# Column blocks 0 to 5 of the last adjacency product moved into the neighbour search, and the norm products on 32-row groups

## The chip, the cores and the metric

The kernel runs on one core of a Trainium2 chip. A core has TensorE (PE in the profile; PEld is its weight load), VectorE (DVE), ScalarE (ACT), GpSimd (POOL), and SyncE (SP), which here only issues transfers. SBUF holds tiles of 128 partitions, PSUM takes what TensorE writes, DRAM is reached by DMA. The metric is the device time of one execution in microseconds; lower is better.

## The reference, cut to what matters

N is 8192 nodes, 128 features, and `adj` is a dense 8192 x 8192 float32 matrix. Two graph layers follow each other:

```python
x = layernorm(x + relu((inv_deg[:, None] * A_prime @ x) @ W.T + b))      # layer 0, A_prime from adj
z = leaky_relu(lap_mul(A, x) @ W1 + b1)                                   # layer 1, first product with A
d2 = sq[:, None] + sq[None, :] - 2.0 * (z @ z.T)
S = exp(-sqrt(maximum(d2, 0) + 1e-10) / 2), kept at the 4 best of each row
out = lap_mul(S + A, x) @ W2 + b2                                         # second product with A
x = layernorm(x + out)
```

`lap_mul(A, x)` is `d * (A @ (d * x))` with `d = rowsum(A) ** -0.5`. In the last one `d` needs the four best neighbours of the row, so `v3 = d * x` of a row exists only when the search has done that row.

## The kernel before

The matrix is cut into 16 x 16 chunks of 512 x 512 (`IB`, `NB = 16`), a chunk into two steps `g` of 256 columns. The list `chunks` holds (phase, row block b, column block c) in the order of the work, and every engine runs its own program through it, held together by semaphores.

- Phase 0, 256 chunks: `adj` is read, transposed on TensorE, split by ScalarE into `a_hi` (rounded to fp32r) and by VectorE into `a_lo` (the rest), multiplied in three products (`hi*hi`, `lo*hi`, `hi*lo`: 6 matmuls of 512 columns a step), and the transposed chunk is stored in `at_dram`. GpSimd folds rows for the row sums.
- Phase 1, 136 chunks: the rest of the second product, from `at_dram`.
- The search: for each of 64 row tiles `i` (128 rows), TensorE makes 8 slots `c` of 1024 scores in PSUM, 6 matmuls (`products`, L927 to L929) and 2 more that add the norms (`norms`, L934); ScalarE copies each slot to the buffer `scw[i % 2]` (L548); VectorE reads the 8192 scores of a row twice, `max` (L779) and `max_index` (L781). GpSimd turns the 8 values into weights and the new `d` (`weigh`), ScalarE scales `x1` by it, SyncE stores the tile of `v3`.
- Phase 2, 256 chunks: `sc[0]` is filled with all of `v3`, split into `v_hi`, `v_lo`, and all 16 x 16 chunks are loaded from `at_dram` (1 MB each, three buffers `a_nat`), split (ACT L449, DVE L592) and multiplied. GpSimd gathers the four neighbours of each row (L433), VectorE adds them up with their weights (`weighted`, L736 and L739) into `term`, TensorE adds `term` to the sum, ScalarE saves a finished row block (`save_u`, L460), TensorE projects it, VectorE makes the epilogue.

The search works on `scw`, `v_hi` and `v_lo` (there as `z`), `t_ps`. Before, phase 2 begins after it: VectorE's program has the searches of all 64 rows ahead of the first `a_lo` of phase 2, and the norm products take their 0/1 weights from `a_hi[0]` and `a_hi[1]`.

Of the kernel before, what the change touches and what calls it, by code (L numbers as in the profile page):

```python
# [5 lines left out]
STORED = "all"  # L6


def bass_adj_resnorm_d2(nc: bass.Bass, x: bass.AP, adj: bass.AP, t0: bass.AP, alpha: bass.AP,
                        w0: bass.AP, b0: bass.AP, w1: bass.AP, b1: bass.AP, w2: bass.AP, b2: bass.AP,  # L10
                        out: bass.AP):

# [27 lines left out]
    def is_stored(b, c):  # L40
        return STORED == "all" or (STORED == "upper" and c >= b)

# [47 lines left out]
    at_dram = nc.dram_tensor("at_scratch", (NB * NB, P, TI, IB), f32, kind="Internal").ap() if STORED != "none" else None  # L90
# [9 lines left out]
    with ctx:  # L100
# [20 lines left out]
        res = sc[1][:, 4 * GOTS:4 * GOTS + 4, :]  # L121

# [3 lines left out]
        a_t = [sb(f"a_t{s}", [P, 2, IB], f32) for s in range(ATS)]  # L126
        fold = [sb(f"fold{s}", [P, TI, IB // 2], f32) for s in range(2)]
# [44 lines left out]
        tr_done, hi_done, lo_done, mm_done = sem("tr_done"), sem("hi_done"), sem("lo_done"), sem("mm_done")  # L172
        at_done, at_out = sem("at_done"), [sem(f"at_out{s}") for s in range(ATS)]
# [16 lines left out]

        block = ctx.enter_context(nc.Block())

        @block.sync
        def _(sp):
            def load_a(k):
                phase, b, c = chunks[k]
                if k >= SLOTS:
                    old = k - SLOTS
                    if natural[old]:
                        sp.wait_ge(tr_done, trs[2 * old + 2])  # L200
                        if chunks[old][0] == 0:
# [93 lines left out]
            sp.dma_start(sq_rows[0:2 * NB, :].bitcast(f32), sq_dram.rearrange("h (b n) -> (h b) n", n=IB)).then_inc(sq_in, 16)  # L295
# [45 lines left out]
            for k in range(CH1, len(chunks)):  # L341
                if k + SLOTS < len(chunks):
                    load_a(k + SLOTS)
                for b in range(NB):
                    if START2[b] + 8 == 2 * k:
                        load_res(b + 1)
                    if START2[b] + 22 == 2 * k:
                        save_out(b)
# [4 lines left out]
        def _(pool):  # L353
# [51 lines left out]
            def weigh(i):  # L405
# [10 lines left out]
                nc.gpsimd.tensor_tensor(dist[s], dist[s], half, ALU.pow).then_inc(weigh_ops, 1)  # L416
                pool.wait_ge(exp_done, i + 1)
# [3 lines left out]

            for i in range(NT):
                weigh(i)
            for s in range(2):
                pool.wait_ge(v3_out[s], 16 * (NT // 2))
            for b in range(NB):
                for t in range(TI):
                    n = b * TI + t
                    if b > 0 and t == TI - 1:
                        find_rstd(ep2, E2 * (b - 1) + 14, NB + b - 1)  # L430
                    wait(pool, s_done, K * (n - GOTS + 1))
                    for k in range(K):
                        pool.indirect_dma_start(  # L433
# [563 lines left out]
```

## Time and profile before

| what | value |
|---|---|
| device time, 3 runs | median 4194.52 us (4193.87 to 4200.35) |
| profiled execution, device time | 4204.03 us |
| its span, first to last instruction | 4202.2 us |
| mean granted TensorE clock (share of 2.4 GHz) | 0.972 |
| busy over the span | PE 90%, PEld 72%, DVE 78%, ACT 58%, POOL 28% |
| DMA | 1009.84 MB, mean 240 GB/s |

Busy shares are averages over phases with different limits. A matmul's duration in the trace (0.39 us at 512 columns) is longer than the distance to the next one's start, since they are pipelined: rates are read from starts.

### The profile page before, as it was taken

How to read it: one execution, taken by the hardware profiler on the slowest of the kernel's cores; microseconds unless marked ns; L12 is line 12 of the kernel's file. 1: busy time of each engine (PE TensorE's matmuls, PEld its weight loads, DVE VectorE, ACT ScalarE, POOL GpSimd, SP SyncE). 2: the span in 40 equal slices, each digit the busy share in tenths (PEclk: the TensorE clock that was granted, in tenths of full speed). 3: DMA queues.
4: the chain of work that ended last, by engine and by line, in shares of the span. 5: the costliest groups of instructions: out<-in, count | busy, mean ns of one | idle time of the engine just before them, and what ended most of it. 6: DMA issues, size and time to landing. Idle time of an engine off the chain costs nothing.

```text
span 4202.2 us, 48537 instructions
## 1 busy us (share of the span) xinstructions
PE 3790.0 (90%) x18114; PEld 3029.1 (72%) x18114; DVE 3295.1 (78%) x2851; ACT 2435.0 (58%) x2802; POOL 1166.1 (28%) x1056
## 2 busy tenths in 40 slices
PE   6788888899999999999999888988888599999998
PEld 5666777777888888867777677777777466766766
DVE  5666666666665665688888999999999888888887
ACT  5656665555555555567765444444454366666665
POOL 3333333333333333200001111111111243333442
PEclk8999999999999999999999999999999899999999
DMA  9999999999999999989980000000000299999997
GB/s 306 325 324 325 326 325 321 319 325 311 318 320 320 311 308 303 306 323 340 340 320 7 8 8 8 8 8 8 8 8 8 85 339 353 356 351 345 354 351 283
DMA packets 335754, 1009.84 MB, mean 240 GB/s; under 512 B 26624, under 2 KB 76672, under 8 KB 285344
## 3 DMA queue, kind: packets, MB, share of 16 engines
q1 hardware_dynamic: 327328, 989.95, 69.1%
q0 software_dynamic: 8192, 16.79, 1.1%
q8 instruction: 145, 2.38, 0.2%
q14 instruction: 89, 0.73, 0.1%
HBM read 721.62 MB, written 285.02 MB: 240 GB/s over the span
## 4 chain that ended last, share of the span: by engine, by line
DVE 34%; PE 30%; DMA 22%; issue 7%; ACT 6%; POOL 1%; SPq 1%; ACTq 0%; DVEq 0%; POOLq 0%
DVE rparts L779 13%; DMA at_scratch<-a_t 11%; DMA a_nat<-at_scratch 11%; DVE rparts L781 9%; DVE a_lo L592 9%; PE t_ps L820 7%; PE acc L834 5%; PE acc L836 5%; PE acc L835 5%; ACT a_hi L449 4%; PE x_ps L844 2%; PE x_ps L842 2%; PE x_ps L843 2%; ACT a_t L455 1%; POOL fold L365 1%
## 5 line engine op out<-in xcount | busy, mean ns | idle before, releaser
L834 PE MATMUL acc<-a_hi,v_hi 128*128 128x512 f32 x2592 | 1114.9, 430 | 98.3 <-DVE a_lo L592 65.2
L592 DVE TENSOR_TENSOR a_lo<-t_ps,a_hi 128x1024 fp32r<-128x1024 f32 x512 | 626.3, 1224 | 676.0 <-ACT a_hi L449 674.5
L592 DVE TENSOR_TENSOR a_lo<-a_nat,a_hi 128x1024 fp32r<-128x1024 f32 x784 | 949.0, 1221 | 182.4 <-ACT a_hi L449 175.9
L449 ACT ACTIVATE a_hi<-a_nat 128x1024 fp32r<-128x1024 f32 x784 | 817.9, 1058 | 424.2 <-DMA a_nat<-at_scratch 258.8
L836 PE MATMUL acc<-a_lo,v_hi 128*128 128x512 f32 x2592 | 1031.9, 398 | 0.0
L835 PE MATMUL acc<-a_hi,v_lo 128*128 128x512 f32 x2592 | 1028.7, 397 | 0.0
L455 ACT ACTIVATE a_t<-t_ps 128x1024 f32<-128x1024 f32 x512 | 526.2, 1028 | 706.3 <-DMA at_scratch<-a_t 493.9
L365 POOL TENSOR_TENSOR fold<-a_nat 128x1024 f32<-128x1024 f32 x256 | 616.8, 2409 | 1096.6 <-DVE rparts L598 1083.6
L548 ACT ACTIVATE sc<-t_ps 128x1024 f32<-128x1024 f32 x512 | 519.4, 1027 | 563.6 <-PE t_ps L934 368.0
L834 PEld LDWEIGHTS acc<-a_hi,v_hi 128*128 128x128 f32 x2592 | 496.3, 191 | 322.2 <-DVE a_lo L592 142.4
L820 PE MATMUL t_ps<-consts,a_nat 128*128 128x128 f32 x4096 | 552.9, 280 | 172.5 <-DVE a_lo L592 100.8
L820 PEld LDWEIGHTS t_ps<-consts,a_nat 128*128 128x128 f32 x4096 | 485.8, 144 | 268.3 <-issue 212.2
L836 PEld LDWEIGHTS acc<-a_lo,v_hi 128*128 128x128 f32 x2592 | 494.9, 191 | 113.1
L779 DVE MAX8 rparts<-sc 128x8 f32<-128x8192 f32 x64 | 555.2, 8675 | 19.3 <-ACT sc L548 19.3
L781 DVE FIND_INDEX8 rparts<-rparts,sc 128x8 uint32<-128x8192 f32 x64 | 555.8, 8685 | 0.0
L835 PEld LDWEIGHTS acc<-a_hi,v_lo 128*128 128x128 f32 x2592 | 498.9, 192 | 66.7
L927 PE MATMUL t_ps<-v_hi 128*128 128x512 f32 x1024 | 418.3, 409 | 125.0 <-ACT sc L548 124.2
L449 ACT ACTIVATE a_hi<-t_ps 128x1024 fp32r<-128x1024 f32 x512 | 524.7, 1025 | 0.0
L929 PE MATMUL t_ps<-v_hi,v_lo 128*128 128x512 f32 x1024 | 411.3, 402 | 0.0
L928 PE MATMUL t_ps<-v_lo,v_hi 128*128 128x512 f32 x1024 | 411.1, 401 | 0.0
L927 PEld LDWEIGHTS t_ps<-v_hi 128*128 128x128 f32 x1024 | 199.5, 195 | 191.8 <-ACT sc L548 150.4
L934 PE MATMUL t_ps<-a_lo,a_hi 128*128 128x512 f32 x1024 | 323.8, 398 | 0.0
(84 smaller groups left out, 3073.0 us busy)
## 6 DMA issues: line engine op xcount, KB each, us to landing
a_nat<-at_scratch SPq DMA_DIRECT2D x392, 1024.0 KB, 5.3
a_nat<-in_adj_dram SPq DMA_DIRECT2D x256, 1024.0 KB, 8.6
at_scratch<-a_t SPq DMA_DIRECT2D x512, 512.0 KB, 8.2
term<-in_x_dram SPq DMA_DIRECT2D x16, 256.0 KB, 9.1
x_scratch<-y SPq DMA_DIRECT2D x16, 256.0 KB, 9.8
term<-x_scratch SPq DMA_DIRECT2D x64, 64.0 KB, 1.8
v_scratch<-term SPq DMA_DIRECT2D x64, 64.0 KB, 1.5
sc<-x_scratch SPq DMA_DIRECT2D x16, 256.0 KB, 5.5
```

Of the source, the lines that this page charges most:

```text
L365: nc.gpsimd.tensor_tensor(fold[k % 2][:, :, :], a_nat[k % SLOTS][:, :, 0:IB // 2], a_nat[k % SLOTS][:, :, IB // 2:IB], ALU.add).then_inc(f ...
L449: nc.scalar.activation(a_hi[g % SPLITS][:, :, :], src, ACT.Copy).then_inc(hi_done, 1)
L455: nc.scalar.activation(a_t[n % ATS][:, :, :], t_ps[trs[g] % 2][:, :, :], ACT.Copy).then_inc(at_done, 1)
L548: nc.scalar.activation(scw[i % 2][:, c * JW:(c + 1) * JW], t_ps[c % 2][:, :, :].rearrange("p a n -> p (a n)"), ACT.Copy).then_inc(sc_done, 1)
L592: nc.vector.tensor_tensor(a_lo[g % SPLITS][:, :, :], src, a_hi[g % SPLITS][:, :, :], ALU.subtract).then_inc(lo_done, 1)
L779: nc.vector.max(m8[s], scw[s]).then_inc(topk, 1)
L781: nc.vector.max_index(i8[s], m8[s], scw[s]).then_inc(topk, 1)
L820: done = nc.tensor.transpose(t_ps[n % 2][:, jj, t * P:(t + 1) * P], a_nat[k % SLOTS][:, t, col:col + P], ident)
L834: nc.tensor.matmul(into[:, :], hi[:, j, :], a, start=start, stop=False)
L835: nc.tensor.matmul(into[:, :], lo[:, j, :], a, start=False, stop=False)
L836: done = nc.tensor.matmul(into[:, :], hi[:, j, :], r, start=False, stop=stop)
L927: nc.tensor.matmul(o, zi_hi, hi, start=True, stop=False)
```

## The change

The chunks of phase 2 are divided. Column blocks 0 to 5 of all 16 row blocks (96 of the 256 chunks, 192 steps) become phases 3, 4 and 5 (column groups `[0]`, `[1, 2]`, `[3, 4, 5]`) and are multiplied between the score slots of rows 7 to 61 of the search, one step about every 2.28 slots (192 steps over 438 slots). The other 160 chunks (10 in a row block) remain in phase 2. For the moved steps GpSimd makes `a_lo` instead of VectorE, also for the first six steps of what remains; `a_hi`/`a_lo` 0 and 1 are their two buffers. `v3` of the 24 row tiles needed is split as it is made (`ve_hi` by ScalarE, `ve_lo` by GpSimd). The sum of each (group, row block) is a run, 48 in all: ScalarE copies it from PSUM, from run 16 on GpSimd adds the stored sum of the groups before (`add_part`), SyncE stores it in `u2_dram`. In phase 2 VectorE adds that stored sum when a row block is finished, in place of ScalarE's copy.

The norm product of a slot was two matmuls over all 128 partitions, of which 32 held data. Now the four rows that a block needs lie in one of four 32-row groups (`tile_position=(at, 0)`, `at` = 0 or 32, then 64 or 96), and the two matmuls of a slot use neighbouring groups. This takes one half of `a_hi[2]` for the weights, and eight small transfers instead of one for `sq_rows`.

```diff
@@ -50,10 +47,14 @@
-    chunks += [(2, b, c) for b in range(NB) for c in range(NB)]
-    G0, G1, G2 = 2 * NB * NB, 2 * CH1, 2 * len(chunks)
-    natural = [phase == 0 or not is_stored(b, c) for phase, b, c in chunks]
-    kept = [phase == 0 and is_stored(b, c) for phase, b, c in chunks]
+    EARLY = [[0], [1, 2], [3, 4, 5]]
+    LATE = list(range(6, NB))
+    chunks += [(3 + n, b, c) for n, cols in enumerate(EARLY) for b in range(NB) for c in cols]
+    CHE = len(chunks)
+    chunks += [(2, b, c) for b in range(NB) for c in LATE]
+    G0, G1, GE, G2 = 2 * NB * NB, 2 * CH1, 2 * CHE, 2 * len(chunks)
+    natural = [phase == 0 for phase, b, c in chunks]
...
-    AT2 = [2, 3, 4, 5, 6, 7, 8, 9, 10, 11, 12, 13, 14, 15, 18, 19, 20, 21]
-    SUM2 = [2 + 7 * (m // K) + m % K for m in range(TI * K)]
-    TERM_AT = 2 * NB - 2
+    AT2 = [3, 3, 4, 4, 5, 6, 7, 7, 8, 8, 9, 9, 10, 10, 14, 14, 15, 15]
...
+    FROM, SPAN = 7 * JC, 438
+    early_at = {}
+    for g in range(G1, GE):
+        early_at.setdefault(divmod(FROM + (g - G1) * SPAN // (GE - G1), JC), []).append(g)
+    RUNS = [(3 + n, b) for n in range(len(EARLY)) for b in range(NB)]
+    VES = 5
...
+        split_of.append(g % SPLITS if g < G1 else (g - G1) % 2 if g < GE else (g - GE) % SPLITS)
...
+    POOL_LATE = 6
+    on_pool = [G1 <= g < GE + POOL_LATE for g in range(G2)]
...
+    V_POOL = 3
...
-        PB = NB // 2
-        picks = [a_hi[h][:, :, :].rearrange("p a (b n) -> p (a b) n", n=P) for h in range(2)]
-        sq_hi, sq_lo = a_lo[0][:, 0, 0:P], a_lo[0][:, 0, P:2 * P]
-        sq_rows = a_lo[1][:, 0, :]
+        part = y[:, :, :].rearrange("p t n -> p (t n)")
+
+        RG = 4
+        picks = a_hi[2][:, 0, :].rearrange("p (b n) -> p b n", n=P)
+        sq_rows = a_lo[2][:, 0, :]
+        sq_hi, sq_lo = a_lo[2][:, 1, 0:P], a_lo[2][:, 1, P:2 * P]
...
+            for h in range(2):
+                of_block = sq_dram[h, :].rearrange("(q r n) -> r q n", r=RG, n=IB)
+                for r in range(RG):
+                    at = 32 * r + 4 * h
+                    sp.dma_start(sq_rows[at:at + 4, :].bitcast(f32), of_block[r]).then_inc(sq_in, 16)
...
+            def after_early(g):
+                if g % 2 == 1:
+                    load_a(g // 2 + SLOTS)
+                r = RUNS.index(chunks[g // 2][:2])
+                if g == first[RUNS[r]] + 1 and r > 0:
+                    save_ue(r - 1)
+                    if r >= NB:
+                        load_ue(r)
...
+            load_a(CHE + SLOTS)
+            save_v3_tile(NT - 2)
+            load_a(CHE + SLOTS + 1)
+            load_a(CHE + SLOTS + 2)
+            save_v3_tile(NT - 1)
...
+            def evac_lo(g):
+                pool.wait_ge(hi_done, g + 1)
+                nc.gpsimd.tensor_tensor(a_lo[split_of[g]][:, :, :], a_nat[g // 2 % SLOTS][:, 2 * (g % 2):2 * (g % 2) + 2, :],
+                                        a_hi[split_of[g]][:, :, :], ALU.subtract).then_inc(lop_done, 1)
...
+            def add_part(r):
+                pool.wait_ge(ue_saved, r + 1)
+                pool.wait_ge(ue_in, 16 * (r - NB + 1))
+                nc.gpsimd.tensor_tensor(u_sb[:, :], u_sb[:, :], part, ALU.add).then_inc(ue_added, 1)
...
+            for n in range(V_POOL):
+                evac_lo(GE + 2 * n)
+                evac_lo(GE + 2 * n + 1)
+                split_v2(n)
+                if n == 1:
+                    weigh_b(NT - 2)
+            weigh_a(NT - 1)
+            weigh_b(NT - 1)
...
+                nc.scalar.activation(ve_hi[c % VES][:, i % TI, :], x1_t[i % 2], ACT.Copy,
+                                     scale=d_all[:, i:i + 1]).then_inc(vehi_done, 1)
...
+                    for g in early_at.get((i, c), []):
+                        if g + 2 < GE:
+                            evac_hi(g + 2)
+                        r = RUNS.index(chunks[g // 2][:2])
+                        if r > 0 and g == first[RUNS[r]]:
+                            save_ue(r - 1)
...
+            def add_part(b):
+                dve.wait_ge(mm_done, last[2, b] + 1)
+                wait(dve, h_done, 2 * NB + b)
+                dve.wait_ge(part_in, 16 * (b + 1))
+                nc.vector.tensor_tensor(u_sb[:, :], acc[b % 2][:, :], part2, ALU.add).then_inc(u2_added, 1)
...
-            evac_lo(G1)
-            evac_lo(G1 + 1)
-            split_v2(0)
-            for g in range(G1, G2):
-                if g < G1 + 2 * NB and g % 2 == 0 and (g - G1) // 2 + 1 < NB:
-                    split_v2((g - G1) // 2 + 1)
-                if g + 2 < G2:
+            for g in range(GE, G2):
+                n = (g - GE) // 2 + 1
+                if g % 2 == 0 and V_POOL <= n < len(LATE):
+                    split_v2(n)
+                if GE + POOL_LATE <= g + 2 < G2:
                     evac_lo(g + 2)
                 for b in range(NB - 1):
+                    if START2[b] + 1 == g:
+                        add_part(b)
                     for n in range(E2):
                         if START2[b] + AT2[n] == g:
                             epilogue2(b, n)
-                b = (g - G1) // (2 * NB)
+                b = (g - GE) // (2 * len(LATE))
                 for m in range(TI * K):
-                    at = SUM2[m] if b > 0 else 8 + 6 * (m // K) + m % K // 2
-                    if first[2, b] + at == g:
+                    if first[2, b] + (1 if b > 0 else 2) + m == g:
                         weighted(b, m)
...
-                    done = nc.tensor.matmul(t_ps[c % 2][:, h, :], picks[n // PB][:, n % PB, :], sq_rows, start=False, stop=True)
+                    at = 32 * (n % RG)
+                    done = nc.tensor.matmul(t_ps[c % 2][:, h, :], picks[at:at + 32, n // RG, :], sq_rows[at:at + 32, :],
+                                            start=False, stop=True, tile_position=(at, 0))
                 done.then_inc(gr_done, 1)
+
+            def early(g):
+                phase, b, c = chunks[g // 2]
+                r = RUNS.index((phase, b))
+                if g == first[phase, b]:
+                    wait(pe, ue_saved, r - 1)
+                    if b == 0:
+                        pe.wait_ge(velo_done, TI * (max(EARLY[phase - 3]) + 1))
+                multiply(g)
...
                     products(i, c)
                     norms(c)
+                    for g in early_at.get((i, c), []):
+                        early(g)
```

TensorE in the search. Before, one slot after the other: two norm matmuls (L934), six products (L927 to L929), and so on.

```order
L934 MATMUL t_ps<-a_lo,a_hi 128x512 x2
L927 MATMUL t_ps<-v_hi 128x512
L928 MATMUL t_ps<-v_lo,v_hi 128x512
L929 MATMUL t_ps<-v_hi,v_lo 128x512
L927 MATMUL t_ps<-v_hi 128x512
L928 MATMUL t_ps<-v_lo,v_hi 128x512
L929 MATMUL t_ps<-v_hi,v_lo 128x512
L934 MATMUL t_ps<-a_lo,a_hi 128x512 x2
L927 MATMUL t_ps<-v_hi 128x512
```

Now, at a slot that has an early step (L1009 to L1011 are `multiply`, L1102 to L1104 the products, L1110 the norms on row groups):

```order
L1110 MATMUL t_ps<-a_lo,a_hi 128x512 x2
L1009 MATMUL acc<-a_hi,ve_hi 128x512
L1010 MATMUL acc<-a_hi,ve_lo 128x512
L1011 MATMUL acc<-a_lo,ve_hi 128x512
L1009 MATMUL acc<-a_hi,ve_hi 128x512
L1010 MATMUL acc<-a_hi,ve_lo 128x512
L1011 MATMUL acc<-a_lo,ve_hi 128x512
L1102 MATMUL t_ps<-v_hi 128x512
L1103 MATMUL t_ps<-v_lo,v_hi 128x512
L1104 MATMUL t_ps<-v_hi,v_lo 128x512
L1102 MATMUL t_ps<-v_hi 128x512
```

Six matmuls of a moved step stand between one slot's norms and the next slot's products, at 192 of the 512 slots; the two norm matmuls stand between full-array ones at each slot.

GpSimd at the end of the search. Before (L418, L420: the end of `weigh` of row 62; then `weigh` of row 63; L433: gathers):

```order
L418 TENSOR_TENSOR rparts<-rparts,rsum 128x1
L420 TENSOR_TENSOR d_all<-rparts,small 128x1
L408 COPY u_sb<-rparts 128x4
L409 TENSOR_SCALAR rparts<-rparts 128x4
L411 TENSOR_TENSOR rparts<-rparts,sq_all 128x4
L414 TENSOR_SCALAR rparts<-rparts 128x4
L416 TENSOR_TENSOR rparts<-rparts 128x4
L418 TENSOR_TENSOR rparts<-rparts,rsum 128x1
L420 TENSOR_TENSOR d_all<-rparts,small 128x1
L433 DMA sc<-v_scratch,u_sb 128x128 x28
L375 TENSOR_SCALAR small<-aggr 128x4
```

Now (L515: `a_lo` of a step, L533: `v_lo` of a column block, L509 and L511: the end of `weigh` of row 62):

```order
L515 TENSOR_TENSOR a_lo<-a_nat,a_hi 128x1024 x2
L533 TENSOR_TENSOR v_lo<-sc,v_hi 128x512
L515 TENSOR_TENSOR a_lo<-a_nat,a_hi 128x1024 x2
L533 TENSOR_TENSOR v_lo<-sc,v_hi 128x512
L509 TENSOR_TENSOR rparts<-rparts,rsum 128x1
L511 TENSOR_TENSOR d_all<-rparts,small 128x1
L515 TENSOR_TENSOR a_lo<-a_nat,a_hi 128x1024 x2
L533 TENSOR_TENSOR v_lo<-sc,v_hi 128x512
L496 COPY u_sb<-rparts 128x4
```

Six `a_lo` and three `v_lo` of phase 2 now stand on GpSimd between the two last rows' weighing, ahead of that of row 63 and so ahead of every gather.

VectorE after the last search. Before (L781 the last `max_index`; L592 `a_lo`, L607 `v_lo`):

```order
L781 MAX_INDEX rparts<-rparts,sc 128x8
L592 TENSOR_TENSOR a_lo<-a_nat,a_hi 128x1024 x2
L607 TENSOR_TENSOR v_lo<-sc,v_hi 128x512 x2
L592 TENSOR_TENSOR a_lo<-a_nat,a_hi 128x1024 x2
L607 TENSOR_TENSOR v_lo<-sc,v_hi 128x512
L592 TENSOR_TENSOR a_lo<-a_nat,a_hi 128x1024 x2
L607 TENSOR_TENSOR v_lo<-sc,v_hi 128x512
L592 TENSOR_TENSOR a_lo<-a_nat,a_hi 128x1024 x2
L607 TENSOR_TENSOR v_lo<-sc,v_hi 128x512
```

Now (L911 and L914: `weighted`, which read what GpSimd gathered; L759 `a_lo`, L775 `v_lo`):

```order
L956 MAX_INDEX rparts<-rparts,sc 128x8
L911 TENSOR_SCALAR term<-sc,u_sb 128x128
L914 SCALAR_TENSOR_TENSOR term<-sc,u_sb,term 128x128
L775 TENSOR_TENSOR v_lo<-sc,v_hi 128x512
L759 TENSOR_TENSOR a_lo<-a_nat,a_hi 128x1024
L914 SCALAR_TENSOR_TENSOR term<-sc,u_sb,term 128x128
L759 TENSOR_TENSOR a_lo<-a_nat,a_hi 128x1024
```

The first two steps of adding up neighbours now stand directly behind the last search, ahead of VectorE's first `a_lo`; before, eleven `a_lo` stood ahead of them.

## Rows read from the trace of the kernel before

**Rows 1.** The page's costliest groups: busy us, mean ns of one, idle before.

```profile
L365 POOL TENSOR_TENSOR fold<-a_nat 128x1024 f32<-128x1024 f32 x256 | 616.8, 2409 | 1096.6 <-DVE rparts L598 1083.6
...
L779 DVE MAX8 rparts<-sc 128x8 f32<-128x8192 f32 x64 | 555.2, 8675 | 19.3 <-ACT sc L548 19.3
L781 DVE FIND_INDEX8 rparts<-rparts,sc 128x8 uint32<-128x8192 f32 x64 | 555.8, 8685 | 0.0
```

**Rows 2.** Busy time by stretch, the search and 13 row blocks of phase 2.

```profile
core 0: us, PE busy (x) PEld busy (x) DVE busy (x) ACT busy (x) POOL busy (x), PEclk, DMA share, GB/s
2222.00:3335.00 1113.00, 966.89 (x4027) 776.87 (x4025) 1110.80 (x193) 544.74 (x698) 165.14 (x442) 0.96 0.04 11
...
3457.00:4137.00 680.00, 646.41 (x2706) 472.57 (x2705) 586.62 (x845) 440.19 (x431) 269.91 (x234) 1.00 0.94 352
```

**Rows 3.** Timeline of row tiles in the search: start us, us, what, [idle before].

```profile
2691.40 8.67 DVE L779 MAX8 rparts<-sc 128x8 f32<-128x8192 f32 x1
...
2701.18 0.41 PEld L934 LDWEIGHTS t_ps<-a_lo,a_hi 128*128 128x128 f32 x2
2701.41 0.62 PE L934 MATMUL t_ps<-a_lo,a_hi 128*128 128x512 f32 x2
...
2702.54 0.39 PE L927 MATMUL t_ps<-v_hi 128*128 128x512 f32 x1
...
2703.22 0.62 PE L934 MATMUL t_ps<-a_lo,a_hi 128*128 128x512 f32 x2
...
2708.79 8.68 DVE L779 MAX8 rparts<-sc 128x8 f32<-128x8192 f32 x1
2708.94 0.19 POOL L408 COPY u_sb<-rparts 128x4 uint32<-128x4 uint32 x1 [10.21 <-DVE rparts L781]
...
2710.04 0.80 PE L927 MATMUL t_ps<-v_hi 128*128 128x512 f32 x1 [2.58 <-ACT sc L548]
...
2712.77 1.06 PE L934 MATMUL t_ps<-a_lo,a_hi 128*128 128x512 f32 x2
```

**Rows 4.** Waits in the stretch 2300 to 3300: total us, times, longest.

```profile
PE t_ps L927 <- ACT sc L548: 113.2, 56, 2.6
```

**Rows 5.** ScalarE's copies of finished row blocks in phase 2.

```profile
L460 ACT ACTIVATE u_sb<-acc x16: 576/597/604, 3404.6 to 4188.9; 128x512 f32<-128x512 f32 x16
```

**Rows 6.** Waits in phase 2, 3450 to 4100.

```profile
ACT a_hi L449 <- DMA a_nat<-at_scratch: 161.8, 155, 3.0
PEld acc L834 <- DVE a_lo L592: 105.5, 240, 1.9
```

**Rows 7.** Transfers of 3457 to 4137 (13 row blocks).

```profile
DMA packets 50377, 239.16 MB, mean 352 GB/s; under 512 B 7065, under 2 KB 20377, under 8 KB 23702
```

**Rows 8.** Groups by line, VectorE's `a_lo` in 3480 to 4120.

```profile
L592 DVE TENSOR_TENSOR a_lo<-a_nat,a_hi 128x1024 fp32r<-128x1024 f32 x393 | 475.8, 1220 | 84.4 <-ACT a_hi L449 82.5
```

**Rows 9.** Timelines of DVE, POOL and SP from the last search into phase 2.

```profile
3326.22 8.68 DVE L781 FIND_INDEX8 rparts<-rparts,sc 128x8 uint32<-128x8192 f32 x1
3334.82 2.34 DVE L592 TENSOR_TENSOR a_lo<-a_nat,a_hi 128x1024 fp32r<-128x1024 f32 x2
...
3357.89 2.36 DVE L592 TENSOR_TENSOR a_lo<-a_nat,a_hi 128x1024 fp32r<-128x1024 f32 x2 [9.05 <-ACT a_hi L449]
...
3317.58 0.19 POOL L408 COPY u_sb<-rparts 128x4 uint32<-128x4 uint32 x1 [10.23 <-DVE rparts L781]
...
3320.39 0.56 POOL L420 TENSOR_TENSOR d_all<-rparts,small 128x1 f32<-128x1 f32 x1
3334.97 1.11 POOL L408 COPY u_sb<-rparts 128x4 uint32<-128x4 uint32 x1 [14.02 <-DVE rparts L781]
...
3343.40 0.55 POOL L420 TENSOR_TENSOR d_all<-rparts,small 128x1 f32<-128x1 f32 x1
3346.81 1.42 POOL L433 DMA_INDIRECT sc<-v_scratch,u_sb  x1 [2.86 <-DMA v_scratch<-term]
...
3352.46 0.94 POOL L433 DMA_INDIRECT sc<-v_scratch,u_sb  x1 [0.30 <-issue]
```

**Rows 10.** Timelines: the start of the search (SP, DVE), and two `a_hi` on ACT.

```profile
2204.55 0.35 SPq L295 DMA_DIRECT2D a_lo<-sq_scratch  x1
...
2221.86 8.70 DVE L779 MAX8 rparts<-sc 128x8 f32<-128x8192 f32 x1 [19.25 <-ACT sc L548]
...
3321.29 1.99 ACT L449 ACTIVATE a_hi<-a_nat 128x1024 fp32r<-128x1024 f32 x2
```

More of the change, by code:

```diff
@@ L37, in bass_adj_resnorm_d2 @@
     LAG = 5
-    def is_stored(b, c):
-        return STORED == "all" or (STORED == "upper" and c >= b)
     def order0(b):
@@ L328, in _, with load_part2 @@
             load_v3(XP - 1)
+            def load_part2(b):
+                wait(sp, u2_added, b)
+                if b == 0:
+                    sp.wait_ge(ue_out, 16 * len(RUNS))
+                sp.dma_start(part2, u2_dram[b]).then_inc(part_in, 16)
             def load_res(b):
@@ L340, in _ @@
             load_res(0)
-            for k in range(CH1, len(chunks)):
-                if k + SLOTS < len(chunks):
+            load_part2(0)
+            for k in range(CHE, len(chunks)):
+                if CHE + 3 <= k and k + SLOTS < len(chunks):
                     load_a(k + SLOTS)
-                for b in range(NB):
+                for b in range(NB - 1):
+                    if START2[b] + 4 == 2 * k:
+                        load_part2(b + 1)
                     if START2[b] + 8 == 2 * k:
                         load_res(b + 1)
-                    if START2[b] + 22 == 2 * k:
+                    if START2[b] + 16 == 2 * k:
                         save_out(b)
@@ new lines, in _ @@
+            evac_lo(G1)
+            evac_lo(G1 + 1)
+            for i in range(NT):
+                for c in range(JC):
+                    if c == 0 and i >= 2:
+                        weigh_a(i - 2)
+                    if c == 1 and 0 <= i - 3 < LATE[0] * TI:
+                        split_ve(i - 3)
+                    if c == 5 and i >= 2:
+                        weigh_b(i - 2)
+                    for g in early_at.get((i, c), []):
+                        if g + 2 < GE:
+                            evac_lo(g + 2)
+                        r = RUNS.index(chunks[g // 2][:2])
+                        if r > NB and g == first[RUNS[r]]:
+                            add_part(r - 1)
@@ L424, in _, with gather @@
+            add_part(len(RUNS) - 1)
+            weigh_a(NT - 2)
+            for n in range(V_POOL):
[6 more added lines that the diff above has]
+            weigh_b(NT - 1)
             for s in range(2):
                 pool.wait_ge(v3_out[s], 16 * (NT // 2))
+            def gather(n):
+                wait(pool, s_done, K * (n - GOTS + 1))
+                for k in range(K):
+                    pool.indirect_dma_start(
+                        out=got[n % GOTS][:, k, :], out_offset=None, in_=v3_dram[:, :],
+                        in_offset=bass.IndirectOffsetOnAxis(ap=idx[:, n, k:k + 1], axis=0)).then_inc(got_in[n % GOTS], 16)
@@ L426, in _ @@
             for b in range(NB):
                 for t in range(TI):
[L428 to L433, printed above, removed]
-                            out=got[n % GOTS][:, k, :], out_offset=None, in_=v3_dram[:, :],
-                            in_offset=bass.IndirectOffsetOnAxis(ap=idx[:, n, k:k + 1], axis=0)).then_inc(got_in[n % GOTS], 16)
+                    if b > 1 and t == 2:
+                        find_rstd(ep2, E2 * (b - 2) + 14, NB + b - 2)
@@ L436, in _ @@
+                    gather(b * TI + t)
+            find_rstd(ep2, E2 * (NB - 2) + 14, 2 * NB - 2)
             find_rstd(ep2, E2 * (NB - 1) + 14, 2 * NB - 1)
@@ L441, in evac_hi @@
                 k = g // 2
-                wait(act, mm_done, g + 1 - SPLITS)
+                if split_old[g] is not None:
+                    act.wait_ge(mm_done, split_old[g] + 1)
                 if natural[k]:
@@ L549, in evac_scores, with save_ue @@
                                      t_ps[c % 2][:, :, :].rearrange("p a n -> p (a n)"), ACT.Copy).then_inc(sc_done, 1)
+            def save_ue(r):
+                act.wait_ge(mm_done, last[RUNS[r]] + 1)
+                act.wait_ge(h_done, 2 * NB)
+                wait(act, ue_out, 16 * r)
+                nc.scalar.activation(u_sb[:, :], acc[r % 2][:, :], ACT.Copy).then_inc(ue_saved, 1)
+            evac_hi(G1)
+            evac_hi(G1 + 1)
             act.wait_ge(sqt_done, 1)
             nc.scalar.activation(sq_hi, h_ps[:, 0, :], ACT.Copy, scale=-0.5).then_inc(sqh_done, 1)
+            act.wait_ge(rs_done, NB * NB)
             for i in range(NT):
```

193 lines of the change are left out of this document (129 added, 64 removed).

## The prediction

> **What bounds the kernel now.** I read the page's costliest groups first, then busy time by stretch, then the timeline of single row tiles, and the waits last. The reader should see two regimes. In the search VectorE is busy 1110.8 of 1113 us [rows 2] with 64 pairs of passes of 8.68 us [rows 1]; one row tile starts 17.39 us after the other (2691.40, 2708.79) [rows 3]. DMA stands still there (share 0.04). TensorE does a slot of eight matmuls in 1.81 us (2701.41 to 2703.22) [rows 3], 0.2265 us each, so 14.5 us a row; then it waits for VectorE to free a score buffer: 56 times in 1000 us [rows 4], and after such a wait the two norm matmuls take 1.06 instead of 0.62 us [rows 3], which is the 1.2 GHz level in place of 2.4 (granted clock 0.96 over the search [rows 2]). These stalls cost nothing today, since VectorE sets the pace.
>
> In phase 2 a row block of 16 chunks takes (4188.9 - 3404.6) / 15 = 52.3 us [rows 5]. There the DMA share is 0.94 at 352 GB/s, VectorE is busy 86% [rows 2], and the largest wait is ScalarE's for `a_nat` [rows 6]. Transfers are what a block waits for: 239.16 MB over 13 blocks [rows 7] are 18.4 MB each, at 352 GB/s 52.3 us, all of it.
>
> **The moved chunks, as they leave phase 2.** A row block loses 6 loads of 1.049 MB and gains one stored sum of 0.26 MB: 12.4 MB, at the same 352 GB/s 35.2 us. VectorE would be busy 586.62 / 13 = 45.1 us [rows 2] less 12 `a_lo` of 1.22 us [rows 8] plus an addition of about 0.7 us, so 31.2 of 35.2 us, nearly today's share: it does not take over. ScalarE loses a copy and 12 `a_hi`. Fifteen blocks: 528 us.
>
> The first block is its own case. VectorE's program now has the first `weighted` right behind the last search, and everything on VectorE queues behind its wait for gathered rows. The chain from the end of the last search: weighing 3.4 us when nothing else runs (3317.58 to 3320.95), 2.9 us from `d` to the first gather (3343.95 to 3346.81), 5.65 us for the issue of four gathers (to 3352.46) [rows 9], about 3 us landing (an estimate): 15 us. What covers it: six `a_lo` on GpSimd during the last search, so TensorE has six steps done when VectorE starts on the seventh. Before, the seventh `a_lo` began at 3357.89, 23 us after the search [rows 9]; the loads of three chunks now stand ahead of the last stores on SyncE, which removes the wait of 9.05 us seen there. The other 14 steps go at the DMA's pace of 1.76 us: 25 us, and 2 to the end of the sum. First block 42, the others 528, the tail as before 4202.2 - 4188.9 = 13 us [rows 5]: 583 us after the search. Before it was 4202.2 - 3334.9 = 867 us [rows 9]. **Phase 2 gives back 284 us.**
>
> **The start of the search.** Two `a_hi` of the first moved chunk (1.99 us for two [rows 10]) now stand on ScalarE ahead of the copy from which the norms come, and eight transfers in place of one, seven more issues at 0.35 us [rows 10]. The first `max` waited 19.25 us on this chain [rows 10], so it is exposed: +4.5 us. GpSimd's preparation (memsets and selects) covers less area than before: nothing.
>
> **The moved chunks, as they enter the search.** Per row (8 slots, 192 steps in 438 slots, that is 3.51 steps) TensorE has 48 product matmuls and 21.0 of the moved steps, 69.0 x 0.2265 = 15.6 us at the full clock, and 8 pairs of norm matmuls. TensorE then hardly idles, so it keeps the 2.4 GHz level; the slow restarts of [rows 3] go, which is why the full-clock distance is the right one. VectorE needs 17.39 us. So all turns on one price that no row shows, the pair of norms on 32-row groups between full-array matmuls. Its bounds: below, both run at once and the pair takes one matmul's distance, 0.23 us; no less, since all 512 columns must pass. Today's pair, one after the other, takes 0.45. Above, each change between full array and row groups lets the pipeline run empty: a matmul lasts 0.39 us at a distance of 0.2265 [rows 3], so each change exposes up to 0.165 us; and at worst the weights too can't be loaded ahead, 0.19 to 0.2 us each (two in 0.41) [rows 3]. That makes 0.23, 0.39 (one tail exposed), 0.56 (two tails), 0.93 (two tails and two loads). I take 0.39, the inner value between full overlap and two tails, and near what the pair takes today. TensorE's row is then 15.6 + 8 x 0.39 = 18.8 us, 1.37 more than VectorE's 17.39; TensorE becomes the bound by a little. Rows affected: 438 / 8 = 54.75. **The search grows by 75 us.**
>
> A rule of the Trainium skill speaks against this change: TensorEngine Tiling (Array Packing), Tiling Modes, Key Properties, says that changing the tiling mode, not just the tile, drains TensorE. By it the pair would cost the 0.56 of two tails, and the sum would be the 4062 us of the second rival instead of 3989. The same skill, TensorE: Matmul & The Clock Gate, Part 3, says that matmuls in different row groups run at the same time, which alone would be the 3920 us of the first rival. No row here shows either.
>
> **What lies beside other work there.** ScalarE was busy 544.7 of 1113 us [rows 2]; 192 `a_hi` at 1.0 us [rows 10], 48 copies and 24 scalings of a tile add about 231: 776 of 1190, hidden. In order of its program it waits for a moved step's six matmuls (1.36 us) behind a score copy of 1.03 us, then 1.0 us of `a_hi`: 2.6 us before the next slot's scores are ready at 3.1 us. GpSimd: 3.51 subtractions a row at 2.41 us, by the nearest row, the fold of equal size [rows 1], 8.5 us, plus 165.14 / 64 = 2.6 of weighing [rows 2] and under 1 for the sums: 12 of 18.8 us, hidden. While VectorE runs `max` GpSimd's copy takes 0.19 us [rows 3]; while it runs subtractions of two SBUF operands the same copy takes 1.11 [rows 9]. In the search VectorE only reads one operand, so the low price holds. SyncE loads a chunk every 10 us into three buffers: hidden.
>
> **The sum.** 4202.2 + 4.5 + 75 - 284 = 3997 us of span, 3999 of device time by the 1.8 us around the span. The profiled execution took 4204.0, 9.5 us over the median of the runs, so the median to expect is **3989 us**, 4.9% faster. A measurement of this kernel tells 0.2% (8 us) from no change.
>
> **The rivals.**
> - Full overlap: the pair costs 0.23 to 0.30 us. Row 17.5 us, about VectorE's; the search grows by 6 us in place of 75: **3920 us**. For it: the two matmuls read different partitions and write different halves of `t_ps`. Against: full-array matmuls stand on both sides. Chance 0.27.
> - Two drains: 0.56 us a pair, row 20.1 us, the search grows by 148: **4062 us**. Chance 0.21.
> - Two drains and unhidden weights: 0.93 us, row 23.1, the search grows by 311 and takes back more than phase 2 gives: **4225 us**, slower. It decides from 0.86 us a pair on (280 / 54.75 = 5.1 us a row above VectorE's). For it: a third of TensorE's time is between row groups and full array. Against: loads overlap matmuls everywhere in the trace. Chance 0.05.
> - GpSimd as the bound: if a subtraction took 4.8 us instead of 2.41 (rounding to fp32r, VectorE's reads beside it), its row would be 17 + 3.5 = 20.5 us, the search +170: **4084 us**. Chance 0.04.
> - Forecast, pair 0.31 to 0.50 us (no overlap at all, 0.45, is in it and gives 4016): chance 0.38.
> - The rest, 0.05: the chain of the first blocks, or blocks that don't shrink with the bytes (37 us in place of 35.2 would add 27 us); still faster for the most part.
>
> From 3905 (full overlap, late blocks a little better) to 4090 (two drains, late blocks of 37) lie the first, the second, the fourth and my forecast; about 2 in 10 is left to the tails. Faster 0.93, within 0.2% 0.02, slower 0.05.
>
> **What would show it.** The distance between the last product of a slot and the first of the next (the pair's price); row tiles on VectorE 18.8 us apart in the middle of the search, with idle time ended by the score copy; granted clock near 1.00 there; first `weighted` about 15 us after the last search; row blocks of phase 2 35 us apart with the DMA share still about 0.94; GpSimd's subtraction at 2.4 us. I am wrong if the row tiles stay at 17.4 us or go above 20, or if phase 2's blocks stay over 37 us.

## The result, and the profile after

The changed kernel takes 4151.6 us (median of 4 runs, 4136.4 to 4154.0) against 4194.2 us before in the same series: ratio 0.989, 95% interval 0.987 to 0.991. It is faster by 1.1%, where 4.9% (3989 us, at most 4090) was forecast. The profiled execution took 4136.4 us, 4134.6 us of span.

Busy time of the changed kernel by stretch: the search (2212 to 3516), and 14 row blocks of phase 2.

```profile
core 0: us, PE busy (x) PEld busy (x) DVE busy (x) ACT busy (x) POOL busy (x), PEclk, DMA share, GB/s
2212.00:3516.00 1304.00, 1283.40 (x5190) 839.60 (x5188) 1115.61 (x192) 783.37 (x960) 675.66 (x692) 0.99 0.30 103
3608.00:4121.00 513.00, 451.94 (x1888) 320.90 (x1886) 439.01 (x753) 283.79 (x276) 314.66 (x237) 1.00 0.92 329
```

Beside [rows 2]: the search grew from 1113 to 1305 us. VectorE's work in it is nearly the same (1116 us for 1111), so it now idles 188 us there, and TensorE is busy 98%. Its granted clock is at the 2.4 GHz level nearly throughout (0.99, before 0.96), so this is not lost to slow restarts.

VectorE's timeline, the starts of `max` in the middle of the search and around its end:

```profile
2211.45 8.70 DVE L954 MAX8 rparts<-sc 128x8 f32<-128x8192 f32 x1 [23.63 <-ACT sc L700]
...
2711.51 8.70 DVE L954 MAX8 rparts<-sc 128x8 f32<-128x8192 f32 x1 [4.11 <-ACT sc L700]
2731.82 8.70 DVE L954 MAX8 rparts<-sc 128x8 f32<-128x8192 f32 x1 [2.82 <-ACT sc L700]
2753.40 8.70 DVE L954 MAX8 rparts<-sc 128x8 f32<-128x8192 f32 x1 [4.09 <-ACT sc L700]
...
3507.65 8.69 DVE L956 FIND_INDEX8 rparts<-rparts,sc 128x8 uint32<-128x8192 f32 x1
3537.42 0.29 DVE L911 TENSOR_SCALAR term<-sc,u_sb 128x128 f32<-128x128 f32 x1 [21.09 <-DMA sc<-v_scratch,u_sb]
```

Row tiles stand 20.3 us (three moved steps) and 21.6 us (four) apart, 20.9 in the mean, where [rows 3] had 17.39. The waits of the search, 2400 to 3400, show what took the place of [rows 4]:

```profile
POOL a_lo L515 <- ACT a_hi L592: 420.8, 161, 5.1
ACT sc L700 <- PE t_ps L1110: 290.2, 367, 1.0
DVE rparts L954 <- ACT sc L700: 165.6, 48, 4.1
PEld t_ps L1110 <- issue: 136.3, 382, 0.4
...
PEld t_ps L1102 <- issue: 52.8, 215, 0.2
```

TensorE's wait for a free score buffer [rows 4] is gone; VectorE waits for ScalarE's copy, and ScalarE for the norm matmuls (L1110). GpSimd waits for ScalarE, so GpSimd is not late. TensorE's weight loads for the norms and for the first product behind them (L1102) stand still on "issue": for no semaphore that the profile shows. TensorE's timeline, one slot:

```profile
2703.97 0.39 PE L1103 MATMUL t_ps<-v_lo,v_hi 128*128 128x512 f32 x1
2704.20 0.39 PE L1104 MATMUL t_ps<-v_hi,v_lo 128*128 128x512 f32 x1
2704.51 0.50 PE L1110 MATMUL t_ps<-a_lo,a_hi 32*128 32x512 f32 x2
2704.95 0.50 PE L1102 MATMUL t_ps<-v_hi 128*128 128x512 f32 x1
2705.28 0.40 PE L1103 MATMUL t_ps<-v_lo,v_hi 128*128 128x512 f32 x1
...
2706.54 0.50 PE L1110 MATMUL t_ps<-a_lo,a_hi 32*128 32x512 f32 x2
```

and the weight loads of the same stretch:

```profile
2703.97 0.19 PEld L1104 LDWEIGHTS t_ps<-v_hi,v_lo 128*128 128x128 f32 x1
2704.51 0.18 PEld L1110 LDWEIGHTS t_ps<-a_lo,a_hi 32*128 32x128 f32 x2 [0.35 <-issue]
2704.95 0.19 PEld L1102 LDWEIGHTS t_ps<-v_hi 128*128 128x128 f32 x1 [0.25 <-issue]
```

The pair lasts 0.50 us together (0.62 in [rows 3]), so the two matmuls do overlap. But 0.31 us pass from the last product to the pair and 0.44 from it to the next product, the second product follows 0.33 after the first instead of 0.23, and a weight load that stands a matmul ahead between full-array matmuls (2703.97 for the matmul of 2704.20) here starts with its own matmul. From pair to pair it is 2.03 us where [rows 3] had 1.81: less six products of 0.2265 us the pair costs 0.67 us here, and 0.66 by the mean row tile, (20.9 - 15.6) / 8.

VectorE's sums of finished row blocks in phase 2, in place of [rows 5], and the waits of its first block (3516 to 3572):

```profile
L875 DVE TENSOR_TENSOR u_sb<-acc,sc x16: 681/683/692, 3571.0 to 4121.2; 128x512 f32<-128x512 f32 x16
```

```profile
ACT a_hi L592 <- PE acc L1011: 21.5, 14, 12.2
DVE term L911 <- DMA sc<-v_scratch,u_sb: 21.1, 1, 21.1
```

The timelines of GpSimd, TensorE and VectorE in it, at its start (the end of GpSimd's subtractions, then the first step of weighing row 63) and at its end:

```profile
3518.73 4.69 POOL L515 TENSOR_TENSOR a_lo<-a_nat,a_hi 128x1024 fp32r<-128x1024 f32 x2 [1.98 <-ACT a_hi L592]
...
3524.58 0.19 POOL L496 COPY u_sb<-rparts 128x4 uint32<-128x4 uint32 x1
...
3563.43 1.13 PE L1029 MATMUL acc<-consts,term 128*128 128x128 f32 x8 [1.97 <-DVE term L914]
...
3566.93 0.39 PE L1011 MATMUL acc<-a_lo,v_hi 128*128 128x512 f32 x1
...
3567.08 3.95 DVE L759 TENSOR_TENSOR a_lo<-a_nat,a_hi 128x1024 fp32r<-128x1024 f32 x3 [2.26 <-ACT a_hi L592]
3570.95 0.68 DVE L875 TENSOR_TENSOR u_sb<-acc,sc 128x512 f32<-128x512 f32 x1
```

TensorE's last product of the block (3566.93) ends at about 3567.3, 51.0 us after the search; VectorE adds the sum 3.6 us later, behind three `a_lo`.

A block takes (4121.2 - 3571.0) / 15 = 36.7 us. By stages, from these starts (phase 2 counted from the end of the last `max_index`, 3334.9 and 3516.3):

| stage, us | before | forecast | after |
|---|---|---|---|
| search | 1113 | 1188 | 1305 |
| phase 2 in all | 867 | 583 | 618 |
| its first block | 69.7 | 42 | 54.7 |
| its other blocks | 52.3 | 35.2 | 36.7 |
| its tail | 13.3 | 13 | 13.4 |

### The profile page after: what moved, and what is told of

The parts are those of the page before. It is cut to its first block, busy times and chain, and to the rows that moved or that the text cites. A ratio compares the mean times of both kernels' runs of the same rounds, so it can differ in the third digit from the quotient of the medians.

```text
span 4134.6 us, 49351 instructions
## 1 busy us (share of the span) xinstructions
PE 3824.5 (92%) x18114; PEld 2868.5 (69%) x18114; DVE 3072.8 (74%) x2660; ACT 2460.9 (60%) x2852; POOL 1729.1 (42%) x1316
## 4 chain that ended last, share of the span: by engine, by line
PE 58%; DMA 18%; DVE 12%; ACT 6%; issue 3%; POOL 2%; SPq 1%; ACTq 0%; POOLq 0%; DVEq 0%
DMA at_scratch<-a_t 10%; DMA a_nat<-at_scratch 8%; PE acc L1009 8%; DVE a_lo L759 7%; PE t_ps L995 7%; PE t_ps L1102 7%; PE acc L1011 7%; PE acc L1010 7%; PE t_ps L1104 5%; PE t_ps L1103 5%; PE t_ps L1110 5%; ACT a_hi L592 4%; PE x_ps L1019 2%; PE x_ps L1017 2%; PE x_ps L1018 2%
## 5 line engine op out<-in xcount | busy, mean ns | idle before, releaser
L759 DVE TENSOR_TENSOR a_lo<-t_ps,a_hi 128x1024 fp32r<-128x1024 f32 x512 | 626.0, 1224 | 664.4 <-ACT a_hi L592 663.3
L592 ACT ACTIVATE a_hi<-a_nat 128x1024 fp32r<-128x1024 f32 x784 | 820.4, 1058 | 478.7 <-PE acc L1011 240.1
L1009 PE MATMUL acc<-a_hi,v_hi 128*128 128x512 f32 x2208 | 952.7, 431 | 101.2 <-DVE a_lo L759 71.3
L1011 PE MATMUL acc<-a_lo,v_hi 128*128 128x512 f32 x2208 | 878.5, 398 | 0.0
L1010 PE MATMUL acc<-a_hi,v_lo 128*128 128x512 f32 x2208 | 875.0, 396 | 0.0
L759 DVE TENSOR_TENSOR a_lo<-a_nat,a_hi 128x1024 fp32r<-128x1024 f32 x586 | 710.8, 1221 | 138.8 <-ACT a_hi L592 132.2
L515 POOL TENSOR_TENSOR a_lo<-a_nat,a_hi 128x1024 fp32r<-128x1024 f32 x198 | 473.1, 2390 | 479.8 <-ACT a_hi L592 479.7
L1009 PEld LDWEIGHTS acc<-a_hi,v_hi 128*128 128x128 f32 x2208 | 422.4, 191 | 278.2 <-DVE a_lo L759 135.0
L592 ACT ACTIVATE a_hi<-t_ps 128x1024 fp32r<-128x1024 f32 x512 | 524.8, 1025 | 0.0
L1011 PEld LDWEIGHTS acc<-a_lo,v_hi 128*128 128x128 f32 x2208 | 421.3, 191 | 96.9
L1010 PEld LDWEIGHTS acc<-a_hi,v_lo 128*128 128x128 f32 x2208 | 424.3, 192 | 56.5
L1102 PE MATMUL t_ps<-v_hi 128*128 128x512 f32 x1024 | 439.1, 429 | 6.5 <-ACT sc L700 5.7
L1104 PE MATMUL t_ps<-v_hi,v_lo 128*128 128x512 f32 x1024 | 402.7, 393 | 0.0
L568 POOL DMA_INDIRECT sc<-v_scratch,u_sb x256 | 342.9, 1340 | 79.0 <-issue 70.7
```

Of the source, the lines that this page charges most:

```text
L592: nc.scalar.activation(a_hi[split_of[g]][:, :, :], src, ACT.Copy).then_inc(hi_done, 1)
L759: nc.vector.tensor_tensor(a_lo[split_of[g]][:, :, :], src, a_hi[split_of[g]][:, :, :], ALU.subtract).then_inc(lo_done, 1)
L1009: nc.tensor.matmul(into[:, :], hi[:, j, :], a, start=start, stop=False)
L1010: nc.tensor.matmul(into[:, :], lo[:, j, :], a, start=False, stop=False)
L1011: done = nc.tensor.matmul(into[:, :], hi[:, j, :], r, start=False, stop=stop)
L1102: nc.tensor.matmul(o, zi_hi, hi, start=True, stop=False)
```

## The experiments

All are edits of the changed kernel but one. Ratios are to the kernel before in the same series. Two theories stood against each other for the search: TensorE, by the price of a switch between full array and row groups; and ScalarE or GpSimd, by their new work and its order.

**Norms over all 128 partitions.**

```diff
-        picks = a_hi[2][:, 0, :].rearrange("p (b n) -> p b n", n=P)
+        picks = a_hi[2][:, 0, 0:NB]
...
-                    done = nc.tensor.matmul(t_ps[c % 2][:, h, :], picks[at:at + 32, n // RG, :], sq_rows[at:at + 32, :],
-                                            start=False, stop=True, tile_position=(at, 0))
+                    done = nc.tensor.matmul(t_ps[c % 2][:, h, :], picks[:, n:n + 1].to_broadcast([P, P]), sq_rows,
+                                            start=False, stop=True)
```

> The changed kernel, but the two norm matmuls of a slot run over all 128 partitions again; their 0/1 weights are one column per block, read with stride 0. Everything else of the change stays. Theory (the switches between full array and 32-row groups set the price, 0.65 us a pair where two full-array matmuls take 0.45): a slot goes from 2.02 to 1.81 us, a row tile with moved steps from 20.9 to 19.3 us, and 54.75 rows give back about 90 us: 4062 us. Rival (ScalarE or GpSimd sets the row tiles at 20.9 us): no change, 4151 us. Second rival (weights read with stride 0 load slower): slots above 1.9 us, 4100 us or more.

4062.8 us, ratio 0.968 (0.966 to 0.970): 89 us less, as the switch theory had it. Its search took 1227.1 us (2215.6 to 3442.7), so 78 of the 89 us lie there. TensorE's timeline:

```profile
2600.76 0.39 PE L1105 MATMUL t_ps<-v_hi,v_lo 128*128 128x512 f32 x1
2600.99 0.63 PE L1111 MATMUL t_ps<-a_lo,a_hi 128*128 128x512 f32 x2
2601.46 0.40 PE L1010 MATMUL acc<-a_hi,ve_hi 128*128 128x512 f32 x1
2601.69 0.39 PE L1011 MATMUL acc<-a_hi,ve_lo 128*128 128x512 f32 x1
```

The pair itself lasts longer (0.63 us against 0.50), but the next matmul comes 0.47 us behind its start with no gap on either side. ScalarE and GpSimd do all their new work here too, so they did not set the row tiles. The stride-0 weights cost nothing that shows.

**No norm matmuls** (scores without norms).

```diff
             def norms(c):
-                for h in range(JW // IB):
...
-                done.then_inc(gr_done, 1)
+                pass
...
```

> The changed kernel without the norm matmuls (the norms are left out of the scores, so other neighbours are found). Theory (TensorE's matmuls alone set the row tiles): 69 matmuls of 0.2265 us are 15.6 us a row, so VectorE's 17.39 us sets the pace again, the search takes about 1117 us in place of 1305, in all 3963 us. Rival (GpSimd's subtractions or the order of ScalarE's program set them): row tiles stay above 18 us and the time above 4000 us.

3954.6 us, ratio 0.942 (0.939 to 0.944). The search took 1113.1 us, the same as before the change to 0.1 us, with all 192 moved steps in it. VectorE's timeline, two starts of `max`:

```profile
2719.82 8.68 DVE L954 MAX8 rparts<-sc 128x8 f32<-128x8192 f32 x1
...
2737.21 8.67 DVE L954 MAX8 rparts<-sc 128x8 f32<-128x8192 f32 x1
```

Row tiles are back at 17.39 us. So the moved products fit into the search, and the subtractions on GpSimd with them; only the norm pairs do not.

**Both norm matmuls on one row group.** (Most norms are wrong here.)

```diff
-                    ... picks[at:at + 32, n // RG, :], sq_rows[at:at + 32, :], ... tile_position=(at, 0))
+                    ... picks[0:32, n // RG, :], sq_rows[0:32, :], ... tile_position=(0, 0))
```

> The changed kernel, but both norm matmuls of a slot use row group 0 to 31 (so the norms of most blocks are wrong), and can't run at the same time. If the pair overlaps in the changed kernel and the price lies in the switches: one matmul distance more a slot, row tiles 20.9 + 8 x 0.2265 = 22.7 us, the search about 105 us longer, 4256 us. Rival (the two never overlapped, and there is no further cost of a switch beyond 0.1 us each): no change, 4151 us.

4256.4 us, ratio 1.013 (1.011 to 1.016), slower than the kernel before. The search took 1402.4 us: 98 us more. That the time met the 4256 us expected is in part luck: 105 us more were expected of the search, and phase 2, which this edit leaves alone, took 634 us instead of 618. TensorE's timeline:

```profile
2602.59 0.39 PE L1104 MATMUL t_ps<-v_hi,v_lo 128*128 128x512 f32 x1
2602.91 0.73 PE L1110 MATMUL t_ps<-a_lo,a_hi 32*128 32x512 f32 x2
2603.57 0.50 PE L1102 MATMUL t_ps<-v_hi 128*128 128x512 f32 x1
```

The pair lasts 0.73 us instead of 0.50. So in the changed kernel the two groups do run at the same time, and this saves 0.2 us a slot; the switches on both sides (0.32 us ahead, 0.66 from the pair's start to the next product) stay.

**The row groups alone, in the kernel before.**

```diff
-                    ... matmul(t_ps[c % 2][:, h, :], picks[n // PB][:, n % PB, :], sq_rows, start=False, stop=True)
+                    at = 32 * (n % RG)
+                    ... matmul(t_ps[c % 2][:, h, :], picks[at:at + 32, n // RG, :], sq_rows[at:at + 32, :],
+                                            start=False, stop=True, tile_position=(at, 0))
...
```

> The kernel before with the 32-row groups for the norms alone; all of phase 2 stays where it was. Theory: a slot takes 2.02 us in place of 1.81, eight of them 16.2 us, still under VectorE's 17.39 us, so the price is hidden: 4197 us, no difference beyond 8 us (the longer start of the search adds about 3). Rival (the slow restart after TensorE's stall, at 1.2 GHz, pushes the row past 17.39 us): row tiles of 17.6 us or more, over 4210 us.

4197.8 us, ratio 1.001 (0.9995 to 1.002): nothing. The search took 1113.1 us. Its TensorE timeline has the same switches (0.32 us and 0.43 us):

```profile
2601.17 0.39 PE L933 MATMUL t_ps<-v_hi,v_lo 128*128 128x512 f32 x1
2601.49 0.50 PE L939 MATMUL t_ps<-a_lo,a_hi 32*128 32x512 f32 x2
2601.92 0.50 PE L931 MATMUL t_ps<-v_hi 128*128 128x512 f32 x1
```

The price is paid there too, in time that TensorE had left; the moved chunks took that cover away.

**Another order at the start of phase 2.**

```diff
-    POOL_LATE = 6
+    POOL_LATE = 4
...
-    V_POOL = 3
+    V_POOL = 2
...
             load_a(CHE + SLOTS + 1)
-            load_a(CHE + SLOTS + 2)
             save_v3_tile(NT - 1)
+            load_a(CHE + SLOTS + 2)
...
-                    if first[2, b] + (1 if b > 0 else 2) + m == g:
+                    if first[2, b] + (1 + m if b > 0 else 8 + m * 10 // 16) == g:
```

> The changed kernel with another order at the start of phase 2: GpSimd makes four a_lo and two v_lo ahead of weighing row 63 instead of six and three, the last v3 tile is stored ahead of the third chunk load, and VectorE adds up neighbours of the first row block from step 8 to 17 instead of 2 to 17, so its first a_lo does not stand behind the gathers. Theory (the first row block is late, 54.7 us instead of 42, because VectorE waits 21.1 us behind the last search for gathered rows, with GpSimd's subtractions ahead of the weighing): the first block ends about 38 us after the search, 16 us less: 4135 us. Rival (the first block is limited by its loads whatever the order): 4151 us.

4140.4 us, ratio 0.986 (0.984 to 0.988): 11 us under the changed kernel in another series, between the two expectations, and the two intervals overlap. The stages show less: the first block takes 51.5 us (54.7 before), and phase 2 in all 621.5 us, between the changed kernel's 618.3 and the 622.3 of its second profile (below). So no gain over phase 2 is shown. The waits of its first block (3517 to 3570):

```profile
ACT a_hi L592 <- PE acc L1011: 17.9, 11, 7.9
...
DVE term L911 <- DMA sc<-v_scratch,u_sb: 7.8, 2, 6.1
```

and the two longest waits in TensorE's timeline there:

```profile
3540.85 0.79 PE L1009 MATMUL acc<-a_hi,v_hi 128*128 128x512 f32 x1 [6.19 <-DVE a_lo L759]
...
3558.55 2.05 PE L1029 MATMUL acc<-consts,term 128*128 128x128 f32 x8 [4.34 <-DVE term L914]
```

VectorE's one wait of 21.09 us became two of together 7.8 us. Behind the longer one TensorE still waits 6.19 us for an `a_lo`, and at the end of the block it waits 4.34 us for `term`, whose 16 gathers begin only when row 63 is weighed and stored (3527.1) and are issued about 1.4 us apart. TensorE's sum is finished about 48.0 us after the search (3565.1), and VectorE adds it 3.6 us later again. The order took the first wait down; the chain of gathers to its last link and the place of VectorE's addition keep much of the rest.

**Both.**

> Norms over all 128 partitions and the other order at the start of phase 2, both together, nothing left out. The two costs lie one after the other, so the gains add: 4063 - 16 = 4047 us, 3.5% under the kernel before. Rival (one of them hides the other): 4063 us.

4057.2 us, ratio 0.966 (0.964 to 0.968), 3.4% under the kernel before: the lowest time here of a kernel that leaves nothing out. It lies between the 4047 us of added gains and the rival's 4063. Under the full-array version alone it is 5.6 us, less than its own runs differ (4045.3 to 4062.8), and its phase 2 took 622.2 us against 620.9 there: a gain from the order is not shown here either.

**One gather instead of four** (the sums are wrong).

```diff
-                for k in range(K):
+                for k in range(1):
                     pool.indirect_dma_start(
...
```

> The changed kernel with one neighbour of four gathered (its row is used four times, so the sums are wrong); VectorE and TensorE do the same work. Row blocks of phase 2 took 36.7 us where 35.2 was forecast by bytes at one rate. Theory (small packets cost more DMA time per byte than the chunk loads, 3.7 against 2.6 us a MB as solved from the two kernels' blocks): 0.79 MB less a block is about 3.1 us, blocks of 33.6 us, 4100 us in all. Rival one (every byte costs the same, 334 GB/s): 2.35 us less, 4113 us. Rival two (VectorE, which is busy 86%, sets the blocks): no change, 4151 us.

4102.6 us, ratio 0.978 (0.976 to 0.980). The blocks:

```profile
L875 DVE TENSOR_TENSOR u_sb<-acc,sc x16: 681/684/692, 3563.1 to 4080.2; 128x512 f32<-128x512 f32 x16
```

34.5 us a block, 2.2 less than in the changed kernel's profile. But the seven profiles here whose later blocks do the same work (this kernel twice and the runs with other norms, none, or another order) have 36.7 to 37.3 us a block, so the difference is 2.2 to 2.8 us. It holds neither the 2.35 of rival one nor my 3.1 apart from the other: whether a gathered byte costs more than a loaded byte stays open. It fits transfers as what sets most of a block (DMA share 0.92), but it is no clean proof: the edit also took some 15 us of issuing gathers from GpSimd's 22.5 us of work a block, and no run takes the two apart. That the time came to 49 us less has to do with the ends too (first block 50.9, tail 12.0 us, search start 4 us sooner).

**Less work on VectorE in phase 2** (three of four neighbours not added up).

```diff
-                    nc.vector.scalar_tensor_tensor(term[:, t, :], got[n % GOTS][:, k, :], s_w[:, n, k:k + 1], term[:, t, :],
-                                                   ALU.mult, ALU.add).then_inc(s_done, 1)
+                    nc.vector.engine_nop().then_inc(s_done, 1)
```

> The changed kernel, with VectorE adding up only the first of the four gathered neighbours (the other three multiply-adds of a row tile are left out, so the sums are wrong); all transfers stay. It takes 12 operations of 0.34 us, about 3.1 to 4 us of VectorE's time, from a row block of phase 2. One gather instead of four took 2.2 us from a block of 36.7. Theory (transfers set a block for the most part, VectorE for the rest over the 35.2 us by bytes): a block loses at most 1.5 us, 4128 to 4145 us. Rival one (VectorE sets the block): it loses 3 us or more, under 4105 us. Rival two (transfers alone): within 0.5 us, 4145 to 4152 us.

4132.9 us, ratio 0.984 (0.982 to 0.987). Blocks of 36.2 us, 0.5 less than in the changed kernel's first profile, 0.8 less than in its second (below) and 1.1 less than the longest of the seven. VectorE was busy 2.5 us less a block (28.9 for 31.4). It does not set the blocks alone; it adds a little.

**The changed kernel again.**

> The changed kernel unaltered, beside the kernel before once more and in the same series as the run without three of the multiply-adds, to see how far its stages repeat. Both theories expect 4150 us within 8, row tiles of 20.9 us, and blocks of 36.7 us within 0.5; if blocks differ by more from one execution to the other, a difference of 1 us a block between kernels tells nothing.

4151.4 us, ratio 0.989 (0.986 to 0.991). Its search took 1304.9 us, as in the first profile to 0.1 us, its blocks 37.0 us; but it began at 2231.9 instead of 2211.5. These 20 us between the two executions lie ahead of the first `max`, in phases 0 and 1, the same in both: a difference of some 10 us between kernels must be read from the stage, not from the time. Phase 2 took 622.3 us, 4.0 more than in the first profile, so a gain of a few us there is not told from chance either.

## Why the prediction was wrong, by its own steps

- **The pair of norms on row groups, 0.39 us:** the step that failed. It measured 0.66 us, above the 0.56 of two exposed tails and below the 0.93 with both loads exposed as well. Of the rivals it stands nearest to the second, two drains. That the 0.10 us above it is a part of the weight loads is my reading of their late starts; no run takes the two apart. TensorE's row came to 20.9 us, not 18.8, beyond the 20 that I had named as a sign of being wrong, and the search grew by 192 us instead of 75. The chance I gave to 0.56 and more was 0.26, and the range ended at two drains with nothing added. I had taken the inner value of four without a row for it, near what the pair took before. The trace agrees with the rule of the Trainium skill that I cited against the change (TensorEngine Tiling (Array Packing), Key Properties: a change of mode drains TensorE): 0.31 and 0.44 us around a pair instead of 0.23 each. It agrees with the one on concurrent groups too (the Trainium skill, TensorE: Matmul & The Clock Gate, Part 3): 0.50 us for the pair, 0.73 when both are in one group. The switches cost more than the overlap saved, since they are paid twice for only two matmuls.
- **The rest of TensorE's row** (69 matmuls at 0.2265 us, 15.6 us): right; without norms VectorE's 17.39 us came back. With full-array norms I would have had 19.3 us, and (1227.1 - 160.9) / 54.75 = 19.5 was measured (160.9: nine and a quarter rows at 17.39). These 0.2 us a row, about 12 us of the search, come without any switch: the other matmuls stand a little more than 0.2265 us apart. Where the pair is charged with all of the excess, as in the 0.66, they are in it.
- **That ScalarE and GpSimd are hidden:** right. GpSimd's subtraction took 2.39 us for 2.41; the search with them and without norms was 1113.1 us.
- **The full clock without TensorE's stalls:** right, 0.99 granted.
- **The start of the search, +4.5 us:** right in size: the first `max` waited 23.63 us for 19.25 [rows 10], 4.4 more.
- **The blocks of phase 2, 35.2 us:** 36.7, so 22 us over 15 blocks. That transfers set most of it, as forecast, fits: 0.79 MB less took 2.2 to 2.8 us, VectorE's 2.5 us less took 0.5 to 1.1. The rate was 334 GB/s (3608 to 4048) where I had taken 352, which at 12.4 MB would be 1.9 us. Why the rate fell was not found, and whether the small packets of the gathers have a part in it is not settled.
- **The first block, 42 us:** 54.7. The wait behind the search was 21.1 and not 15 us: I counted the weighing as starting at once, while GpSimd still had subtractions ahead of it until 3524.6, 8 us after the search. (The landing, for which I had no row, took 2.5 us, from 3534.9 to 3537.4.) From there TensorE needed 29.9 us to the end of its sum for 27, 2.0 of them waiting for `term`; I had counted the first four gathers only. And I ended the block with TensorE's sum, while VectorE's addition stands 3.6 us later, behind three `a_lo`.
- **The sum.** 117 us too little for the growth of the search and 35 too much for what phase 2 gives back make 152. The median lies 163 above the forecast; the 11 left are of the size by which phases 0 and 1 vary.

## What to carry to other kernels

Between full-array matmuls a group of row-tiled ones pays for both switches, here 0.2 us more than two whole matmuls; price it by matmuls per switch. Where TensorE has time left it costs nothing; that it pays where many such matmuls follow each other is what this sum suggests, and no run here tried it. An edit that costs nothing while an engine has slack becomes the bill when the same change fills that slack, so work out each engine's new share with all edits in it, and take for an unmeasured switch the dear end when the balance is within 10%. When a queue takes over work ahead of a critical chain, follow that chain to its last link (all sixteen gathers, and the instruction that takes the result), not to the first.

## What the runs showed of the hardware

- Two 512-column matmuls of 32 rows on neighbouring row groups ran together, 0.50 us for both; on the same group 0.73.
- Around such a pair no weight load ran ahead of its matmul: it began with it, after 0.35 and 0.25 us of standing still, and the second full-array matmul behind came 0.33 us after the first.
- Weights read with stride 0 (one column for all 128) loaded with no visible delay (0.47 us for the pair, 0.45 before); the 0/1 weights of 16 blocks then fit into 16 columns.
- GpSimd subtracted 128 x 1024 in 2.39 us (168 times in 2400 to 3400) beside VectorE's `max` and `max_index`, which stayed at 8.69 us.
- The search repeated to 0.1 us between executions; phases 0 and 1 differed by 20 us, and the mean block of an unchanged phase 2 lay between 36.7 and 37.3 us.
